# Conv and column attention on one core: negative part and prelu one step later, store waits moved to the first v row, convolution groups after the q, k, v chunks

## The chip, the cores and the metric

The kernel runs on 1 core of one Trainium2 chip. The metric is the device time of one execution in microseconds (us), median of 3 runs; lower is better.

## The reference, cut to what matters

```python
# feature x: 8 x 256 x 160 x 160, float32; IC = 32
q = prelu(bn(conv1x1(x, q_w)), q_alpha)      # the same for k and val
qr = q.transpose(0, 3, 2, 1).reshape(B * W, H, IC)
kr = k.transpose(0, 3, 1, 2).reshape(B * W, IC, H)
att = softmax(matmul(qr, kr), axis=-1)       # one 160 x 160 matrix per image column
branches = []
for w, d in ((d1_w, 1), (d2_w, 3), (d3_w, 5)):
    t = relu(bn(dconv3x3(val, w, dilation=d)))           # 32 channels each
    t = t.transpose(0, 3, 1, 2).reshape(B * W, H, IC)
    branches.append(matmul(att, t))
res = concatenate(branches, axis=0).reshape(B, W, H, 3 * IC)   # mixes the images
out = prelu(bn(conv1x1(res.transpose(0, 3, 2, 1), o_w)) + x, o_alpha)
```

The reshape at the end makes an output image read attended rows of three other images, so the attended rows go through a tensor `attended` in HBM.

## The kernel before, in words

Every engine runs its own program; semaphores order them. The work is float32 throughout. For each of the 8 images there are two stages.

**Rows to q, k, v, t.** 16 chunks (`s`) of 10 image rows are loaded by SyncE (SP) into a ring of three buffers `xa` (chunks 1 to 4 are loaded ahead, into `t_main`); a load is issued when the chunk that last used its buffer has been multiplied. `qkv` (L438) makes q, k and v of a chunk in the four PSUM banks `hi`. ScalarE (ACT) makes the leaky part in `leak_qkv` (L826), VectorE (DVE) adds the bias and takes the maximum in `keep_qkv` (L668). Then 12 convolution groups (`conv`, L460, the list `CONV`) make the three dilated convolutions from `v_img`: groups 0 to 2 are "main" rows 12 to 20 (320 columns), 3 to 5 "rest" (320 columns), 6 to 11 the other main rows (480 columns). A group is 288 matmul records on PE. Each group writes two halves of one bank set (`lo` or `hi`, chosen by `conv_set`), and ACT and DVE keep one half each (`keep_conv`). The table `EARLY` puts groups 0, 1 and 2 behind chunks 11, 12 and 13; the rest follow chunk 15.

**Columns.** 40 steps `u`, each with 4 image columns: `scores` (L507), row maxima on DVE (`row_max`), exponentials on ACT, transposes (`turn_prob`), the product with t (`attend`), division on DVE (`normalise`), and three stores of `obuf` to `attended` from ACT (`store_attended`, L870). For images 3 to 7 (the second loop, variable `k`) each step also projects four rows of an output image: `turn_z` and `project` (L547, L558) on PE, `keep_zc` (L892) on ACT, `residual` (L746) on DVE, `negative_part` (L897) on ACT, which writes `rbuf`, `prelu_out` (L756) on DVE, which reads `rbuf`, and `store_out` (L879), a store issued from ACT. `zbuf`, `xbuf`, `zt` and `zc` have two buffers, `rbuf` has one.

**Last part.** Three output images are projected alone, in a ring of four buffers. The change does not touch it.

`obuf` lies in the memory that `v_img` takes in the other stage, but not in that of `leak`; hence waits on `att_out`, the stores' semaphores, at the start of the rows stage. An engine runs its instructions in the order written. A wait in ACT's program holds up the DMA issues behind it, and the other way round.

## Time and profile before

| | us |
|---|---|
| median of 3 runs | 4235.29 (4230.52 to 4239.51) |
| the profiled execution, its own time | 4244.04 |
| its span | 4242.1 |
| PE busy | 3736.8 (88%) |
| DVE busy | 2317.2 (55%) |
| ACT busy | 1726.9 (41%) |
| POOL busy | 785.1 (19%) |

The span is that of the profiled execution, which the hardware profiler took; 1.9 us lie around it. Busy shares are averages over stages with different limits, so the stages are read apart: the rows stages, the columns of images 0 to 2 (without projection), those of images 3 to 7 (with it), and the last part.

### The profile page before, as it was taken

To read this page: it belongs to the slowest core of one execution; us is meant where nothing else is said; L and a number is where in the kernel's file an instruction comes from. 1 tells how busy PE (TensorE), PEld (TensorE's weight loads), DVE (VectorE), ACT (ScalarE), POOL (GpSimd) and SP (SyncE) were. 2 spreads that over 40 slices of the span, in tenths; PEclk is the share of its full clock that TensorE was granted. 3 is DMA by queue.
4 is the path that set the end of the run, shared out by engine and by line. 5 is a ranking of instruction groups with operands and counts; after the bars stand their busy time and mean duration, and the time that the engine had idled before them with its cause. 6 is when DMAs were issued, how large, how long until landed. Compare 5 with 4: busy or idle time off the path is not lost.

```text
span 4242.1 us, 168578 instructions
## 1 busy us (share of the span) xinstructions
PE 3736.8 (88%) x70112; PEld 2831.7 (67%) x70112; DVE 2317.2 (55%) x4084; ACT 1726.9 (41%) x3365; POOL 785.1 (19%) x669
## 2 busy tenths in 40 slices
PE   7998999899899998999988999889988999887877
PEld 3686478468647886578855788458874688755554
DVE  4254335425433775347752577426764277677777
ACT  3253335325333553235532454324543255444444
POOL 0062025005301331023300233003320033200000
PEclk9999999999999999999999999999999999988799
DMA  7114323511433777347773478616786177699999
GB/s 264 38 56 152 126 55 105 192 53 51 156 126 117 243 242 236 128 151 245 253 245 94 159 244 272 232 53 197 244 277 204 29 233 245 219 352 349 354 343 347
DMA packets 571360, 814.45 MB, mean 192 GB/s; under 512 B 67872, under 2 KB 406784, under 8 KB 570624
## 3 DMA queue, kind: packets, MB, share of 16 engines
q1 hardware_dynamic: 356864, 515.44, 37.9%
q10 hardware_dynamic: 213760, 288.39, 19.3%
q8 instruction: 560, 9.18, 0.9%
q14 instruction: 176, 1.44, 0.1%
HBM read 499.65 MB, written 288.36 MB: 186 GB/s over the span
## 4 chain that ended last, share of the span: by engine, by line
PE 45%; issue 16%; ACTq 10%; ACT 9%; DVE 9%; DMA 8%; DVEq 1%; POOL 0%; SPq 0%; POOLq 0%
PE lo L484 11%; ACTq L877 8%; PE hi L484 8%; PE hi L451 7%; ACT rbuf L901 6%; PE hi L455 5%; PE lo L514 4%; PE hi L618 3%; DVE nmax L720 3%; DMA attended<-obuf 3%; DMA out<-t_main 3%; PE hi L539 2%; ACT prob L888 2%; PE hi L543 2%; DVE t_main L802 2%
## 5 line engine op out<-in xcount | busy, mean ns | idle before, releaser
L888 ACT ACTIVATE prob<-lo,nmax 128x160 f32<-128x160 f32 x1600 | 490.4, 398 | 602.7 <-DVE nmax L720 602.7
L564 PE MATMUL hi<-zc,wout 97*128 97x256 f32 (+1 forms) x2400 | 502.1, 360 | 143.8 <-ACT zc L895 143.8
L564 PEld LDWEIGHTS hi<-zc,wout 97*128 97x128 f32 x2400 | 420.0, 195 | 233.5 <-ACT zc L895 188.4
L759 DVE SCALAR_TENSOR_TENSOR zbuf<-rbuf,unleak,zbuf 128x1280 f32<-128x1280 f32 x200 | 356.5, 1783 | 399.6 <-ACT rbuf L901 399.6
L484 PE MATMUL lo<-v_img,wconv 32*32 32x320 f32 (+8 forms) x16128 | 482.9, 500 | 63.7 <-issue 63.7
L514 PE MATMUL lo<-k_img,qdiag 128*128 128x160 f32 x3200 | 509.3, 307 | 29.5 <-POOL qdiag L392 24.9
L392 POOL TENSOR_TENSOR qdiag<-q_img,signed_quarter 128x640 f32<-128x640 f32 x320 | 519.0, 1623 | 8.5 <-PE lo L514 8.3
L402 POOL TENSOR_TENSOR t_apart<-t_rest,quarter 128x388 f32<-128x388 f32 x320 | 269.0, 841 | 1234.0 <-PE hi L543 1234.0
L514 PEld LDWEIGHTS lo<-k_img,qdiag 128*128 128x128 f32 x3200 | 456.1, 194 | 37.7 <-issue 31.5
L484 PEld LDWEIGHTS lo<-v_img,wconv 32*32 32x32 f32 x16128 | 322.1, 103 | 215.7 <-issue 152.9
L618 PE MATMUL hi<-k_img,wout 96*128 96x320 f32 x960 | 342.8, 508 | 91.2 <-ACT k_img L935 84.8
L834 ACT ACTIVATE leak<-hi,leakbias,alphas 128x400 f32<-128x400 f32 (+1 forms) x384 | 272.2, 712 | 354.9 <-PE hi L451 132.9
L539 PE MATMUL hi<-t_apart,pcol 128*32 128x97 f32 x12800 | 342.5, 254 | 58.7 <-DVE probT L732 43.1
L484 PE MATMUL hi<-v_img,wconv 32*32 32x480 f32 (+8 forms) x11520 | 354.2, 516 | 28.1 <-DVE v_img L682 14.6
L720 DVE TENSOR_REDUCE nmax<-lo 128x3 f32<-128x480 f32 (+1 forms) x640 | 336.3, 566 | 72.2 <-PE lo L514 72.0
L901 ACT ACTIVATE rbuf<-zbuf 128x1280 f32<-128x1280 f32 x200 | 254.4, 1272 | 287.0 <-DVE zbuf L753 219.7
L451 PE MATMUL hi<-xa,wqkv 128*32 128x400 f32 x3072 | 316.9, 534 | 53.1 <-issue 23.8
L539 PEld LDWEIGHTS hi<-t_apart,pcol 128*32 128x32 f32 x12800 | 272.6, 112 | 105.9 <-issue 83.2
L543 PE MATMUL hi<-t_main,probT 128*32 128x97 f32 x12800 | 335.8, 251 | 0.0
L753 DVE TENSOR_TENSOR zbuf<-hi,xbuf 128x512 f32<-128x512 f32 (+1 forms) x600 | 323.6, 591 | 18.7 <-PE hi L564 12.7
L484 PEld LDWEIGHTS hi<-v_img,wconv 32*32 32x32 f32 x11520 | 245.2, 103 | 127.9 <-issue 79.9
L618 PEld LDWEIGHTS hi<-k_img,wout 96*128 96x128 f32 x960 | 198.2, 217 | 187.3 <-DVE t_main L796 88.1
(75 smaller groups left out, 4069.7 us busy)
## 6 DMA issues: line engine op xcount, KB each, us to landing
xa<-x SPq DMA_DIRECT2D x192, 800.0 KB, 7.7
xbuf<-x SPq DMA_DIRECT2D x200, 640.0 KB, 5.5
out<-zbuf ACTq DMA_DIRECT2D x200, 640.0 KB, 4.4
attended<-obuf ACTq DMA_DIRECT2D x960, 80.0 KB
t_main<-x SPq DMA_DIRECT2D x120, 640.0 KB, 10.2
out<-t_main ACTq DMA_DIRECT2D x120, 640.0 KB, 7.7
t_main<-x SPq DMA_DIRECT2D x64, 800.0 KB, 11.2
zt<-attended SPq DMA_DIRECT2D x200, 240.0 KB, 5.5
```

The source lines that it names most:

```text
L392: pool.tensor_tensor(qdiag[:, m].rearrange("c q (g p) -> c q g p", g=G), q_img[:, u, :].rearrange("c (p q) -> c q p", q=NQ).unsqueeze(2).t ...
L451: mm = pe.matmul(bank[IC * g:IC * g + IC, 0:PXQ], wqkv[:, t, n, :], rows[:, :, :, WG * g:WG * g + WG].rearrange("p n r w -> p r n w"), sta ...
L484: mm = pe.matmul(banks[IC * o:IC * o + IC, g, 0:rows * cols].rearrange("p (r w) -> p r w", r=rows)[:, r0:r1, c0:c1], wconv[IC * g:IC * g + ...
L514: mm = pe.matmul(s_ps[n][:, H * a:H * a + H], qdiag[:, m, q, :], k_img[:, u, :], start=True, stop=True)
L539: pe.matmul(pv_ps[IC * g:IC * g + IC, NV * q:NV * q + NV], pcol[:, m, q, :], t_apart[:, m, g, :], start=(q == 0), stop=False)
L543: mm = pe.matmul(pv_ps[IC * g:IC * g + IC, NV * q:NV * q + NV], probT[:, m, q, IC * g:IC * g + IC], t_main[:, WG * g + u, :], start=False, ...
L564: mm = pe.matmul(pr_parts[n][:, f, :], wout[:, 128 * f:128 * f + 128], zc[:, m, y:z], start=True, stop=True)
L618: pe.matmul(tail_pr[2 * n + f][:, 0:2 * W], wout[0:NB, 128 * f:128 * f + 128], ring_zc[:, m % 2, 2 * W * n:2 * W * n + 2 * W], start=True, ...
L720: dve.tensor_reduce(nmax[:, m, a:z], s_ps[n][:, 0:H * (z - a)].rearrange("p (q j) -> p q j", j=H), AX_X, ALU.max, negate=True).then_inc(ma ...
L759: dve.scalar_tensor_tensor(out=z, in0=rbuf[:, :], scalar=unleak[:, 3:4], in1=z, op0=ALU.mult, op1=ALU.add).then_inc(z_done, 1)
L888: act.activation(prob[:, m, q].rearrange("p (n c) -> p n c", n=NQ), s_ps[n][:, H * a:H * a + H].rearrange("p (c n) -> p n c", n=NQ), ACT.E ...
L901: act.activation(rbuf[:, :], zbuf[:, m].rearrange("p t n -> p (t n)"), ACT.Relu, scale=-1.0).then_inc(r_ready, 1)
```

## The change

It edits four things. `EARLY` is empty, so all twelve convolution groups follow chunk 15, and `conv_set` alternates `lo` and `hi` from group 0 on; the chunk that groups 1 and 2 wait for is now 15. The waits on `att_out` leave the start of the rows stage on ACT and DVE; DVE waits for both just before the first write of `v_img`, ACT no more. In a step of the columns with projection, ACT does the negative part of the step before (`u - 1`) directly behind `keep_zc`, and the store of `out` moves behind the exponentials; DVE does the prelu of `u - 1` ahead of the residual of `u`. Step 39 is closed by one more negative part and prelu behind the loop. No instruction of arithmetic and no DMA is added or removed.

```diff
--- before.py
+++ after.py
@@ -36,10 +36,10 @@
 KEPT = 5 * NS
 NXA = 3
 UB = WG // G
-CONV = ([("main", (12, 20), d, 10 + d) for d in range(ND)] + [("rest", None, d, 15) for d in range(ND)]
+CONV = ([("main", (12, 20), d, 10 + 5 * (d > 0)) for d in range(ND)] + [("rest", None, d, 15) for d in range(ND)]
         + [("main", (0, 12), d, 15) for d in range(ND)] + [("main", (20, 32), d, 15) for d in range(ND)])
 NCONV = len(CONV)
-EARLY = {11: 0, 12: 1, 13: 2}
+EARLY = {}
 REST_KEPT = 6
 TAPS = [(1, 1)] + [(kh, kw) for kh in range(3) for kw in range(3) if (kh, kw) != (1, 1)]
 
@@ -86,7 +86,7 @@
 
 
 def conv_set(n):
-    return 0 if n < len(EARLY) else (n - len(EARLY) + 1) % 2
+    return n % 2
 
 
 def build(nc, x, wq, wk, wv, wd1, wd2, wd3, wo, bn_row, bn_col, alpha, out):
@@ -679,6 +679,9 @@
                                 in1=leak[:, n, part].rearrange("p (n w) -> p n w", n=BLK),
                                 op0=ALU.add, op1=ALU.max).then_inc(kept, 1)
                     else:
+                        if s == 0:
+                            for i in (0, 1):
+                                dve.wait_ge(att_out[i], b * (NH * ATT_DMAS * 16) + 16)
                         dve.scalar_tensor_tensor(
                             out=v_img[:, :, :].rearrange("p (n h) w -> p n (h w)", n=BLK)[:, :, RA * VW * s:RA * VW * (s + 1)],
                             in0=bank[:, 0:PXV].rearrange("p (n w) -> p n w", n=BLK), scalar=colbias[:, 2:3],
@@ -703,8 +706,6 @@
             def rows_to_qkvt(b, k=None):
 
                 dve.wait_ge(pv_done, b * NCH + 2)
-                for m in (0, 1):
-                    dve.wait_ge(att_out[m], b * (NH * ATT_DMAS * 16) + 16)
                 if k is not None:
                     dve.wait_ge(pr_done, k * (3 * NCH) + 1)
                 for s in range(NS):
@@ -768,14 +769,16 @@
                     if u + 1 < WG:
                         row_max(U + 1, 1 - m)
                     if k is not None:
+                        if u > 0:
+                            prelu_out(k * NCH + (u - 1), 1 - m)
                         for n in range(len(PR_PARTS)):
                             residual(k * NCH + u, k, u // 2, n, m)
                     turn_rest(U, m)
-                    if k is not None:
-                        prelu_out(k * NCH + u, m)
                     if u > 0:
                         normalise(b, U - 1, (u - 1) // 2, 1 - m)
                 keep_last_tile(b * NCH + (WG - 1), 1)
+                if k is not None:
+                    prelu_out(k * NCH + (WG - 1), 1)
                 normalise(b, b * NCH + (WG - 1), NH - 1, 1)
 
             with dve.Fori(0, LEAD) as b:
@@ -854,8 +857,6 @@
                 act.wait_ge(pv_done, b * NCH + 2)
                 if k is not None:
                     act.wait_ge(pr_done, k * (3 * NCH) + 1)
-                for m in (0, 1):
-                    act.wait_ge(att_out[m], b * (NH * ATT_DMAS * 16) + 16)
                 for s in range(NS):
                     leak_qkv(b, s)
                     if s in EARLY:
@@ -909,14 +910,16 @@
                     if k is not None:
                         keep_zc(k * NCH + u, m)
                         if u > 0:
-                            store_out(k, u - 1, 1 - m)
+                            negative_part(k * NCH + (u - 1), 1 - m)
                     if u + 1 < WG:
                         exponentials(U + 1, 1 - m)
+                    if k is not None and u > 0:
+                        store_out(k, u - 1, 1 - m)
                     if u > 1:
                         store_attended(b, u - 2, m)
-                    if k is not None:
-                        negative_part(k * NCH + u, m)
                 keep_first_tiles(b * NCH + (WG - 1), 1)
+                if k is not None:
+                    negative_part(k * NCH + (WG - 1), 1)
                 store_attended(b, WG - 2, 0)
                 store_attended(b, WG - 1, 1)
                 if k is not None:
```

ScalarE in one step of the columns with projection, before (`zc` is the transposed attended block, `prob` the exponentials, each `attended` row stands for one of three equal DMAs, `rbuf` is the negative part of this step):

```order
L895 ACTIVATE zc<-hi 96x320 [waits z_turned]
L895 ACTIVATE zc<-hi 96x320 [waits zt_turned]
L881 DMA out<-zbuf 128x2x640
L888 ACTIVATE prob<-lo,nmax 128x160 [waits max_done]
L888 ACTIVATE prob<-lo,nmax 128x160 x2
L888 ACTIVATE prob<-lo,nmax 128x160
L877 DMA attended<-obuf 4x32x160
L901 ACTIVATE rbuf<-zbuf 128x1280 [waits z_done,z_added]
```

The same step of ScalarE after the change:

```order
L896 ACTIVATE zc<-hi 96x320 [waits z_turned]
L896 ACTIVATE zc<-hi 96x320 [waits zt_turned]
L902 ACTIVATE rbuf<-zbuf 128x1280 [waits z_done,z_added]
L889 ACTIVATE prob<-lo,nmax 128x160 [waits max_done]
L889 ACTIVATE prob<-lo,nmax 128x160 x2
L889 ACTIVATE prob<-lo,nmax 128x160
L882 DMA out<-zbuf 128x2x640
L878 DMA attended<-obuf 4x32x160
```

The negative part went from the end of the step to behind `zc`, where it is that of the step before, and the store of `out` from ahead of the exponentials to behind them.

VectorE in one step of the columns with projection, before (`nmax` is `row_max`, `zbuf<-hi,xbuf` the residual, `zbuf<-rbuf` the prelu, `rden` the start of `normalise`):

```order
L732 COPY probT<-lo 128x128 [waits pt_done]
L720 TENSOR_REDUCE nmax<-lo 128x3 [waits s_done]
L720 TENSOR_REDUCE nmax<-lo 128x2 [waits s_done]
L753 TENSOR_TENSOR zbuf<-hi,xbuf 128x2x256 [waits pr_done]
L753 TENSOR_TENSOR zbuf<-hi,xbuf 128x2x128 [waits pr_done]
L759 SCALAR_TENSOR_TENSOR zbuf<-rbuf,unleak,zbuf 128x1280 [waits r_ready]
L737 RECIPROCAL rden<-hi 128x5 [waits pv_done]
```

The same step of VectorE after the change:

```order
L733 COPY probT<-lo 128x128 [waits pt_done]
L721 TENSOR_REDUCE nmax<-lo 128x3 [waits s_done]
L721 TENSOR_REDUCE nmax<-lo 128x2 [waits s_done]
L760 SCALAR_TENSOR_TENSOR zbuf<-rbuf,unleak,zbuf 128x1280 [waits r_ready]
L754 TENSOR_TENSOR zbuf<-hi,xbuf 128x2x256 [waits pr_done]
L754 TENSOR_TENSOR zbuf<-hi,xbuf 128x2x128 [waits pr_done]
L738 RECIPROCAL rden<-hi 128x5 [waits pv_done]
```

The prelu stands ahead of the residual instead of behind it, and `normalise` no longer follows it directly.

TensorE behind chunk 11 of a rows stage, before (each `x8` is one k-half of q, k or v; L484 are the convolutions):

```order
L451 MATMUL hi<-xa,wqkv 32x400 x8
L446 REGISTER_ALU
L455 MATMUL hi<-xa,wqkv 32x500 x8
L464 REGISTER_ALU
L484 MATMUL lo<-v_img,wconv 32x320 x16
```

The same place after the change:

```order
L451 MATMUL hi<-xa,wqkv 32x400 x8
L446 REGISTER_ALU
L455 MATMUL hi<-xa,wqkv 32x500 x8
L446 REGISTER_ALU
L451 MATMUL hi<-xa,wqkv 32x400 x8
```

Chunk 12 follows chunk 11 at once; the first convolution group stands behind chunk 15.

## Rows read from the trace of the kernel before

**Rows 1.** Busy time by stretch: us; busy us (instructions) per engine, PEclk, DMA share, GB/s

```profile
1855.50:2171.40 315.90, 282.57 (x4600) 252.65 (x4600) 219.34 (x398) 157.47 (x360) 95.52 (x79) 0.97 0.74 247
...
1600.00:1620.00 20.00, 17.96 (x322) 16.06 (x323) 13.93 (x27) 8.60 (x21) 4.81 (x4) 1.00 1.04 366
...
1664.10:1720.20 56.10, 55.66 (x581) 27.31 (x582) 31.09 (x59) 24.74 (x35) 0.00 (x0) 0.97 0.79 262
```

**Rows 2.** Who waited for whom: us in total, times, longest

```profile
DVE zbuf L759 <- ACT rbuf L901: 399.6, 200, 7.1
...
PE hi L564 <- ACT zc L895: 143.8, 186, 6.2
```

**Rows 3.** Timeline, columns of image 3, 1484 to 1508: start, length, instruction, idle before

```profile
1485.68 1.27 ACT L901 ACTIVATE rbuf<-zbuf 128x1280 f32<-128x1280 f32 x1 [1.17 <-DVE zbuf L753]
...
1486.86 0.58 ACT L868 ACTIVATE probT<-lo 128x512 f32<-128x512 f32 x1
1486.99 1.55 DVE L759 SCALAR_TENSOR_TENSOR zbuf<-rbuf,unleak,zbuf 128x1280 f32<-128x1280 f32 x1 [1.86 <-ACT rbuf L901]
1487.34 0.74 ACT L895 ACTIVATE zc<-hi 96x320 f32<-96x320 f32 x2
...
1488.13 2.44 PE L564 MATMUL hi<-zc,wout 97*128 97x256 f32 x12 [0.89 <-ACT zc L895]
...
1488.70 0.39 ACTq L881 DMA_DIRECT2D out<-zbuf  x1
...
1489.45 1.04 DVE L720 TENSOR_REDUCE nmax<-lo 128x3 f32<-128x480 f32 x2
1490.13 0.68 ACT L888 ACTIVATE prob<-lo,nmax 128x160 f32<-128x160 f32 x2 [2.05 <-DVE nmax L720]
1490.41 1.61 DVE L753 TENSOR_TENSOR zbuf<-hi,xbuf 128x512 f32<-128x512 f32 x3
...
1490.67 0.57 ACTq L877 DMA_DIRECT2D attended<-obuf  x1
...
1492.83 1.27 ACT L901 ACTIVATE rbuf<-zbuf 128x1280 f32<-128x1280 f32 x1 [1.17 <-DVE zbuf L753]
...
1494.13 2.11 DVE L759 SCALAR_TENSOR_TENSOR zbuf<-rbuf,unleak,zbuf 128x1280 f32<-128x1280 f32 x1 [1.86 <-ACT rbuf L901]
...
1503.09 2.44 PE L564 MATMUL hi<-zc,wout 97*128 97x256 f32 x12 [0.92 <-ACT zc L895]
```

**Rows 4.** Timeline of PE, columns of image 3, steps 1 and 2

```profile
1358.68 0.66 PE L522 MATMUL lo<-ident,prob 128*128 128x128 f32 x4
...
1365.31 0.66 PE L522 MATMUL lo<-ident,prob 128*128 128x128 f32 x4
```

**Rows 5.** Timeline of PE, rows stage of image 1, from chunk 11's end

```profile
458.30 3.73 PE L484 MATMUL lo<-v_img,wconv 32*32 32x320 f32 x138
...
469.21 0.79 PE L484 MATMUL lo<-v_img,wconv 32*32 32x320 f32 x22 [3.25 <-issue]
...
492.11 7.01 PE L484 MATMUL lo<-v_img,wconv 32*32 32x320 f32 x288
```

**Rows 6.** Timeline of PE, the same stage, the groups behind chunk 15

```profile
510.00 7.11 PE L484 MATMUL hi<-v_img,wconv 32*32 32x320 f32 x288 [1.82 <-DVE v_img L682]
516.90 1.72 PE L484 MATMUL lo<-v_img,wconv 32*32 32x320 f32 x59
519.05 3.32 PE L484 MATMUL lo<-v_img,wconv 32*32 32x320 f32 x128 [0.43 <-issue]
...
526.78 3.34 PE L484 MATMUL hi<-v_img,wconv 32*32 32x320 f32 x128 [0.53 <-issue]
...
534.80 9.80 PE L484 MATMUL lo<-v_img,wconv 32*32 32x480 f32 x288
```

**Rows 7.** Stores of `out`, columns of image 3: 1400 to 1600, then 1610 to 1650

```profile
DMA to landing us min/median/max: 3.9/4.6/5.2
...
DMA to landing us min/median/max: 4.3/8.0/11.7
```

## The prediction

> **What bounds the kernel now.** I first split the span by stretches [rows 1], since the 88% of PE is an average. A columns stage with projection takes 315.9 us, PE is busy for 282.6 of them, DMA at 0.74, the clock at 0.97 of 2.4 GHz: neither PE nor DMA is full. There are five such stages, so more than a third of the span. Next I asked who waits for whom [rows 2]. VectorE's prelu waits for ScalarE's negative part 200 times, 2.0 us each, and PE's projection waits for `zc` 186 times, 0.77 us each. Such waits can be harmless, so the third view is the timeline of two steps [rows 3]. Read it as a ring:
>
> - the negative part starts at 1485.68, prelu at 1486.99 (1.31 later) and ends at 1488.54;
> - behind it VectorE divides and copies, and the row maxima start at 1489.45 (0.91);
> - the exponentials start 0.68 after that, at 1490.13;
> - the first store of attended rows is issued 0.54 later, at 1490.67, and three issues bring ScalarE to the next negative part at 1492.83 (2.16, or 0.72 each).
>
> 1.31 + 1.55 + 0.91 + 0.68 + 0.54 + 2.16 = 7.15 us, which is the distance of the two negative parts. The next step is longer (its prelu, at 1494.13, takes 2.11 us and not 1.55; GpSimd is busy at that time), so two steps, from the projection at 1488.13 to that at 1503.09, take 14.96, or 7.48 a step. The negative part also stands ahead of `probT` and `zc` (1486.86, 1487.34), for which PE waits with 0.89 idle. So the step is set by a ring of ScalarE and VectorE. PE alone can do it in 6.63: from 1358.68 to 1365.31, a step without such a wait [rows 4].
>
> In the rows stage twelve chunks take 56.1 us, 4.68 each, with DMA at 0.79 [rows 1]. The groups between the chunks are slow: inside group 0 PE stands 3.25 us for nothing but "issue" while chunk loads are in flight. Group 2, with the loads over, runs in 7.0 us [rows 5]. Behind chunk 15, group 3 starts after an idle 1.82 us for `v_img` [rows 6].
>
> **The change, part by part.**
>
> *Negative part and prelu one step later.* Nothing is added to an engine: the same 1.27, 1.55 and 0.39 us rows. The old ring is cut, because prelu no longer stands ahead of the row maxima on which the exponentials wait. A new ring closes through ScalarE's own order. From the start of `probT`: `zc` starts after 0.48 and the negative part, by the spacing of these rows, some 0.64 later, at 1.12; prelu 1.31 later; it ends after 1.55; the store of `out` is issued 0.16 behind it (1488.54 to 1488.70); the first attended store 0.54 later (0.39 and 0.15 between issues); three of these, 2.16; then the next `probT`. Sum 6.84 us [rows 3]. VectorE's sum (copy about 0.3, maxima 1.04, prelu 1.55, residual 1.61, transpose about 0.3, division about 0.9) is 5.7, below it, and PE has 6.63, so the ring with the stores is last. The exponentials lie inside it: they need the maxima at about 1.9 and stand behind the negative part, at 2.4, and run while the sequencer waits for prelu. `zc` is ready 1.3 us after `probT`, ahead of PE's scores' end. Prelu falls later in PE's step than GpSimd's work and should no longer be 2.1 us long. Saving 7.48 - 6.84 = 0.64 a step. I count 34 steps in four stages and 38 in the last, which has no loads for a next image: 174 steps, **-111 us**.
>
> The store of `out` comes later against the residual that overwrites its buffer. Before, from issue (1488.70) to the second residual behind it (1490.41 + 7.81) were 9.5 us. After: a period of 6.84 less the 0.14 by which the residual stands ahead of the issue in a step, 6.7. In the steady steps such a store lands in 4.6, at most 5.2 us [rows 7], so 1.5 us of cover are left. In the last steps, where the loads of the next image's first chunks join (DMA at 1.04 [rows 1]), it takes up to 11.7 [rows 7]: 5 us of stall where there were 2.2, with two or three such stores in a stage. I take 5 us a stage in four stages, **+20**; the bounds are 0 (DMA is the limit there anyway) and +50. These steps keep the rest of their length.
>
> At the end of a stage the last division stands behind a prelu that nothing covers, at most 1.55 us, five times: **+5**.
>
> *Groups behind the chunks.* Before, from group 0's start (458.30) to the end of group 5 (534.80) go 76.5 us [rows 5, 6]. After, four chunks at 4.68 are 18.7 (DMA cannot give them faster, since they now come without a pause; at PE's own pace they would be 17.5). Then come six groups of 320 columns in a row. Groups 3 to 5 show what that is: 288 + 59 = 347 matmuls run until the first "issue" stall, in 8.6 us (510.00 to 518.62), and from there each 128 matmuls take (526.78 - 519.05) / 2 = 3.87, of which the matmuls are busy for 3.3 [rows 6]. 6 x 288 = 1728, less 347, is 10.8 such blocks, 41.8 us; with 8.6 it is 50.4. So 69.1, a gain of 7.4 us. The idle 1.82 goes inside this: the first group waits for chunk 10 only and `lo` is free. Groups 6 to 11 stay as they are. Eight images, **-59 us**. Bounds: if the first stall comes one block earlier and blocks take 4.3, the gain is 2; with no stall at all, six times the 7.0 us of group 2, it is 15.8.
>
> The stall each 128 matmuls, 256 instructions with their weight loads, looks like instruction fetch. The Trainium skill ("Runtime: NRT & Kernel Launch", section "Instruction fetch mechanics") says that instructions come in blocks of 256 and that fetching is mostly hidden behind issue. The trace agrees with the block and not with the hiding. By the rule the sum would have the gain without stalls, by the rows the smaller one.
>
> *The waits on `att_out`.* ScalarE may start `leak` some 2 us earlier. PE has four banks of lead there and is not released by it. VectorE waits in front of the first `v_img`, when the stores have landed. I cost it at **0**; without the cover it would be 2 us in seven images either way.
>
> Sum: -111 + 20 + 5 - 59 = -145. The profiled execution's own 4244.0 becomes 4099; it stands 8.7 above the median, so the median goes from 4235.3 to about **4090**.
>
> **Rivals.**
>
> *PE becomes the bound of the step, or the stalls vanish.* If issuing four stores costs 0.2 us less than I add up, the step is 6.63, a further -37, 4053. If in addition the six groups ran at 7.0 us each, without stalls, 8 x 8.4 = 67 more, 3986; that is the hiding which the Trainium skill's page "Runtime: NRT & Kernel Launch" states, and groups 4 and 5 don't show it.
>
> The Trainium skill ("DMA: Bandwidth & Descriptors", section "Issuing engines are not separate DMA queues") calls the time to initiate a DMA usually small; by it PE would be the bound. Here four issues hold 2.7 of the 6.84 us [rows 3], so the trace speaks against it.
>
> *The columns gain half.* Something I don't see in the ring, such as a wait between prelu and store, or a prelu that still meets GpSimd (2.1 for 1.55), makes the step 7.15: -57 for -111, 4144. With little from the groups too (2 us an image) it is 4187. The old ring added up to 0.01 us, which speaks against a large hidden part.
>
> *The loads starve chunks 12 to 15 and the stalls are worse behind them.* The prefetched instructions may be fewer when the groups come straight after saturated loads. Break-even of this part is reached at 57.8 us for the six groups, blocks of 4.55. Then the sum is -86, 4149.
>
> *Slower.* The store of `out` becomes the ring: issue, landing L, residual 1.61, PE's transposes about 0.7, `zc` and negative part 2.1, prelu 1.55, 0.16, for two steps: 2T = L + 6.1. With L at 4.6 that is 5.4 a step and slack. It passes 6.84 at L = 7.6, and the whole kernel gets slower when T is over 7.48 + 34 / 174 = 7.68, at L = 9.3. Were every store to take 10.5, T would be 8.3 and the time about 4344. For it: up to 11.7 in the last steps. Against it: at 6.84 a step DMA would be at 0.74 x 7.48 / 6.84, some 0.80, not full.
>
> **How the numbers follow.** My forecast, 4070 to 4115, 0.45; PE-bound 0.09 and no stalls 0.03; half the columns' gain, or little from the groups, 0.32; no change 0.03; slower 0.08. The range 4045 to 4180 leaves the two ends out. A measurement of this kernel tells 0.2%, 8 us, from no change. Faster 0.89, same 0.03, slower 0.08.
>
> **What would show it.** In the profile after, in the steady steps: L760 idle before it for ScalarE near 0.2 us a call or its wait turned to PE; two projections 13.7 apart; PE's projection still waiting about 0.2 for `zc`, and ScalarE going from the last store's issue to `probT` without idle. The chunks in one run of 75 us, then groups 0 and 1 with no stall over 1 us and a stall of 0.5 each 128 matmuls up to group 5. Wrong it is if residuals wait for `out` in the steady steps, if the step is over 7.2, or if the stall inside group 1 is 2 us although no load is in flight.

## The result, and the profile after

| | before | after |
|---|---|---|
| median (lowest to highest), 4 runs each | 4237.40 (4230.52 to 4240.90) | 4132.24 (4119.14 to 4138.87) |
| ratio, 95% interval | | 0.975 (0.9723 to 0.9777) |
| the profiled execution, its span | 4244.04, 4242.1 | 4131.93, 4129.9 |

The change takes 105 us off, 2.5%. The prediction was 4090 with 4045 to 4180: the sign and the range hold, the point is 42 us too low. The page of after, its engines and its chain of waits:

```profile
PE 3714.8 (90%) x70112; PEld 2835.7 (69%) x70112; DVE 2267.1 (55%) x4084; ACT 1704.7 (41%) x3365; POOL 776.1 (19%) x669
...
DMA attended<-obuf 11%; PE lo L484 10%; PE hi L484 10%; ACTq L878 9%; PE hi L451 7%; DVE zbuf L760 6%; PE hi L455 4%; PE lo L514 4%; DMA out<-t_main 4%; PE hi L618 4%; ACT rbuf L902 3%; DMA xa<-x 3%; PE hi L539 3%; ACT zc L896 2%; PE hi L543 2%
```

The landing of attended rows (11%) and ScalarE's issues of them (ACTq L878, 9%) are now the first and the fourth item of the chain. The stages tell where the 112 us between the two spans are. A rows stage is counted from its first PE instruction to the first of the columns behind it, a columns stage from its first to its last:

| us, profiled executions | before | after | difference | predicted |
|---|---|---|---|---|
| eight rows stages | 1543.5 | 1480.7 | -62.8 | -59 |
| columns of images 0 to 2 | 540.7 | 541.4 | +0.7 | 0 |
| columns of images 3 to 7 | 1568.3 | 1514.3 | -54.0 | -111 + 20 + 5 = -86 |
| all the rest | 589.6 | 593.5 | +3.9 | 0 |

So the rows stages came as predicted and the columns 32 us short. The windows of after that answer to [rows 1] (a columns stage of image 4, then 100 us of steady steps of image 3, then the six groups behind the chunks of image 1):

```profile
1807.60:2114.00 306.40, 281.87 (x4600) 252.04 (x4600) 208.77 (x398) 153.10 (x360) 93.92 (x79) 0.98 0.77 254
...
1400.00:1500.00 100.00, 96.34 (x1614) 86.36 (x1606) 72.95 (x141) 53.34 (x126) 33.54 (x28) 1.00 0.78 255
463.40:520.00 56.60, 50.94 (x1955) 33.51 (x1956) 9.44 (x8) 9.59 (x7) 0.00 (x0) 1.00 0.06 15
```

The stage is 9.5 us shorter than before with the same 282 us of PE in it, at a granted clock of 0.98 against 0.97 of 2.4 GHz: it is waits that went, not work. DMA is at 0.77, for 0.74 before, and still not full.

Who waits for whom, after (us in total, times, longest), against [rows 2]:

```profile
DVE obuf L742 <- DMA attended<-obuf: 398.8, 212, 6.1
...
PE hi L564 <- ACT zc L896: 85.9, 165, 4.6
DVE zbuf L760 <- ACT rbuf L902: 80.6, 137, 2.1
```

Prelu's wait for the negative part fell from 399.6 to 80.6 us, PE's for `zc` from 143.8 to 85.9. In their place VectorE's division waits for the stores of attended rows, 398.8 us. Before, this line was:

```profile
DVE obuf L741 <- DMA attended<-obuf: 66.9, 35, 4.6
```

One step of ScalarE and VectorE of after, the columns of image 3 (start, length, instruction, idle before), which answers to [rows 3]:

```profile
1459.87 0.60 ACT L869 ACTIVATE probT<-lo 128x512 f32<-128x512 f32 x1 [3.42 <-PE lo L527]
...
1460.37 0.75 ACT L896 ACTIVATE zc<-hi 96x320 f32<-96x320 f32 x2
...
1461.00 1.27 ACT L902 ACTIVATE rbuf<-zbuf 128x1280 f32<-128x1280 f32 x1
...
1462.31 1.55 DVE L760 SCALAR_TENSOR_TENSOR zbuf<-rbuf,unleak,zbuf 128x1280 f32<-128x1280 f32 x1 [0.52 <-ACT rbuf L902]
...
1464.02 0.39 ACTq L882 DMA_DIRECT2D out<-zbuf  x1
...
1464.58 2.37 ACTq L878 DMA_DIRECT2D attended<-obuf  x3
...
1465.57 0.39 SPq L310 DMA_DIRECT2D xbuf<-x  x1
...
1466.99 0.60 ACT L869 ACTIVATE probT<-lo 128x512 f32<-128x512 f32 x1 [3.31 <-PE lo L527]
```

The ring of the prediction, term by term: `zc` 0.50, negative part 0.63, prelu 1.31, its length with the way to the store 1.71, first attended store 0.56, three issues to the next `probT` 2.41. The sum is 7.12, the distance of the two `probT`. Every term is as predicted within 0.02 but the last: 2.41 for 2.16. In the five stages most of the first 34 steps are 7.0 to 7.2 us, with some of 7.4 to 8.0 among them; the mean is 7.14 to 7.20 in each, for the 6.84 of the prediction and 7.44 before.

A second ring is seen where the division waits. The same view, a step later:

```profile
1467.92 0.66 DVE L742 TENSOR_TENSOR obuf<-hi,rden 128x480 f32<-128x480 f32 x1 [2.20 <-DMA attended<-obuf]
...
1472.24 2.32 ACTq L878 DMA_DIRECT2D attended<-obuf  x3
...
1481.88 0.66 DVE L742 TENSOR_TENSOR obuf<-hi,rden 128x480 f32<-128x480 f32 x1 [1.43 <-DMA attended<-obuf]
```

The block divided at 1467.92 is stored from 1472.24 on, behind the last tile, the maxima, the prelu and the store of `out`, and its buffer comes free at 1481.88, 9.64 us after the first of its three issues. Then the next but one division starts: 13.96 us for two steps, 6.98 a step. Both rings lie above 6.84 and close together: here the second made the step from 1467 to 1474 7.6 long.

The rows stage of image 1, PE behind chunk 15, which answers to [rows 5, 6]:

```profile
463.42 7.01 PE L484 MATMUL lo<-v_img,wconv 32*32 32x320 f32 x282
...
471.54 3.23 PE L484 MATMUL hi<-v_img,wconv 32*32 32x320 f32 x128 [0.24 <-issue]
475.28 3.18 PE L484 MATMUL hi<-v_img,wconv 32*32 32x320 f32 x125 [0.51 <-issue]
...
489.66 3.29 PE L484 MATMUL hi<-v_img,wconv 32*32 32x320 f32 x128 [0.70 <-issue]
...
504.58 3.34 PE L484 MATMUL hi<-v_img,wconv 32*32 32x320 f32 x128 [0.91 <-issue]
508.60 3.04 PE L484 MATMUL hi<-v_img,wconv 32*32 32x320 f32 x128 [0.68 <-issue]
512.62 0.65 PE L484 MATMUL hi<-v_img,wconv 32*32 32x270 f32 x5 [0.98 <-issue]
```

From 463.42 to the first 480-column group at 513.14 are 49.7 us; the prediction had 50.4. Behind the first 323 matmuls a stall comes mostly each 128, in a few places only after twice as many, 0.24 to 0.98 us long, through all six groups (up to 1.12 in the other stages), and no stall of 2 to 4 us is left in groups 0 and 1. The chunks took 74.75 us (388.67 to 463.42), 75 was said.

### The profile page after: what moved, and what is told of

It is laid out like the page before. It is cut to its first block, busy times and chain, and to the rows that moved or that the text cites. A ratio compares the mean times of both kernels' runs of the same rounds, so it can differ in the third digit from the quotient of the medians.

```text
span 4129.9 us, 168538 instructions
## 1 busy us (share of the span) xinstructions
PE 3714.8 (90%) x70112; PEld 2835.7 (69%) x70112; DVE 2267.1 (55%) x4084; ACT 1704.7 (41%) x3365; POOL 776.1 (19%) x669
## 4 chain that ended last, share of the span: by engine, by line
PE 45%; DMA 18%; ACTq 11%; DVE 11%; ACT 7%; issue 7%; POOL 0%; SPq 0%; DVEq 0%; POOLq 0%
DMA attended<-obuf 11%; PE lo L484 10%; PE hi L484 10%; ACTq L878 9%; PE hi L451 7%; DVE zbuf L760 6%; PE hi L455 4%; PE lo L514 4%; DMA out<-t_main 4%; PE hi L618 4%; ACT rbuf L902 3%; DMA xa<-x 3%; PE hi L539 3%; ACT zc L896 2%; PE hi L543 2%
## 5 line engine op out<-in xcount | busy, mean ns | idle before, releaser
L564 PE MATMUL hi<-zc,wout 97*128 97x256 f32 (+1 forms) x2400 | 501.3, 360 | 87.5 <-ACT zc L896 85.9
L869 ACT ACTIVATE probT<-lo 128x512 f32<-128x512 f32 x320 | 191.2, 597 | 856.1 <-PE lo L527 528.2
L484 PE MATMUL hi<-v_img,wconv 32*32 32x320 f32 (+7 forms) x13824 | 413.7, 503 | 27.3 <-issue 26.9
L618 PE MATMUL hi<-k_img,wout 96*128 96x320 f32 x960 | 352.7, 520 | 94.3 <-ACT k_img L938 83.3
L742 DVE TENSOR_TENSOR obuf<-hi,rden 128x480 f32<-128x480 f32 x320 | 210.5, 658 | 410.7 <-DMA attended<-obuf 398.8
L484 PE MATMUL lo<-v_img,wconv 32*32 32x480 f32 (+5 forms) x13824 | 412.2, 505 | 25.2 <-issue 24.2
L484 PEld LDWEIGHTS hi<-v_img,wconv 32*32 32x32 f32 x13824 | 283.7, 103 | 141.7 <-issue 84.8
L484 PEld LDWEIGHTS lo<-v_img,wconv 32*32 32x32 f32 x13824 | 279.1, 103 | 147.3 <-issue 92.2
L451 PE MATMUL hi<-xa,wqkv 128*32 128x400 f32 x3072 | 307.8, 519 | 55.0 <-issue 22.2
L760 DVE SCALAR_TENSOR_TENSOR zbuf<-rbuf,unleak,zbuf 128x1280 f32<-128x1280 f32 x200 | 309.9, 1550 | 81.8 <-ACT rbuf L902 80.6
```

What stands on the lines that cost most here:

```text
L451: mm = pe.matmul(bank[IC * g:IC * g + IC, 0:PXQ], wqkv[:, t, n, :], rows[:, :, :, WG * g:WG * g + WG].rearrange("p n r w -> p r n w"), sta ...
L484: mm = pe.matmul(banks[IC * o:IC * o + IC, g, 0:rows * cols].rearrange("p (r w) -> p r w", r=rows)[:, r0:r1, c0:c1], wconv[IC * g:IC * g + ...
L564: mm = pe.matmul(pr_parts[n][:, f, :], wout[:, 128 * f:128 * f + 128], zc[:, m, y:z], start=True, stop=True)
L618: pe.matmul(tail_pr[2 * n + f][:, 0:2 * W], wout[0:NB, 128 * f:128 * f + 128], ring_zc[:, m % 2, 2 * W * n:2 * W * n + 2 * W], start=True, ...
L760: dve.scalar_tensor_tensor(out=z, in0=rbuf[:, :], scalar=unleak[:, 3:4], in1=z, op0=ALU.mult, op1=ALU.add).then_inc(z_done, 1)
```

## The experiments

All were compared with the kernel before on the same chip. Ratios are to it; the change itself has 0.975. "Projecting columns" are the sum of the five stages of images 3 to 7, "rows" that of the eight rows stages, in the profiled execution.

**1. The two halves of the change alone.** `conv_only` is the kernel before with the three edits of the groups (`CONV`, `EARLY`, `conv_set`); `columns_only` is the kernel before with the moved negative part, prelu and store.

> The kernel before with only the convolution groups moved behind the chunks. By the stages of the two traces the rows stages gained 63 us in eight: 4174 plus or minus 8. Rival: part of that comes from the store waits that left ScalarE; then 4185 to 4200.

> The kernel before with only the negative part and prelu moved (convolution groups and store waits as before). By the stages of the two traces (316 to 306 us in four stages, 304 to 291 in the last) the columns gained 54 us: 4183 plus or minus 8. Rival (the parts help each other): if the gain of the columns depends on the other edits, over 4200.

| | median us | ratio | rows | projecting columns |
|---|---|---|---|---|
| conv_only | 4192.51 | 0.9863 (0.9833 to 0.9893) | 1482.7 | 1566.3 |
| columns_only | 4193.19 | 0.9871 (0.9844 to 0.9898) | 1527.0 | 1523.6 |

The product of the ratios is 0.9736, the whole change has 0.975. The halves add up, and each stage moves mainly with its own half. How far the rows stages move by themselves has to be known for what follows: `columns_only` leaves those of the kernel before as they are and has 1527.0 for 1543.5, and `attended_ahead` below leaves those of the change and has 1496.7 for 1480.7. So 15 us in the sum of the rows stages tell nothing, and the 61 of `conv_only` do.

**2. The waits on `att_out` alone.** The kernel before, with those waits moved to the first `v_img` as in the change.

> The kernel before with only the waits for the attended stores moved (off ScalarE, on VectorE to the first write of v_img). Theory: leak starts some 2 us earlier at seven stage starts, but PE has banks enough to run through; nothing changes, 4248 plus or minus 8 against the kernel before of the same chip. Rival (PE is let go earlier): 2 us in seven stages, 14 us less.

4228.58 us, ratio 0.9996 (0.9968 to 1.0024). No effect is seen, as the prediction said; the interval leaves room for 14 us at most.

**3. The store of attended rows ahead of the exponentials.**

```diff
                             negative_part(k * NCH + (u - 1), 1 - m)
+                            store_attended(b, u - 2, m) if u > 1 else None
                     if u + 1 < WG:
                         exponentials(U + 1, 1 - m)
                     if k is not None and u > 0:
                         store_out(k, u - 1, 1 - m)
-                    if u > 1:
+                    if k is None and u > 1:
                         store_attended(b, u - 2, m)
```

> Theory (late stores): after the change the step of the projecting columns is 7.1 to 7.2 us because the three attended stores are issued behind the store of out, which waits for prelu. Two rings go through them: ScalarE's own order (the third issue, then probT, zc, negative part, prelu, store of out, stores), and the landing of the attended stores, 9.6 us, for which VectorE's division waits. With the three stores issued directly behind the negative part, ahead of the exponentials, both rings open; the wait of the division for the attended stores is gone and the step falls to PE's own 6.63 to 6.8. 174 steps times about 0.45: 4050 to 4070 us. Rival 1 (bandwidth): DMA is at 0.78 in these steps and the stores land late whatever their place; then the time stays within 15 us of 4132. Rival 2 (exponentials): they come some 1 us later and PE's transposes wait for them; then over 4132.

4115.34 us, 0.9685 (0.9647 to 0.9722), projecting columns 1487.2, 27 less than after. The expected 4050 to 4070 was missed. The division's wait for attended rows is 61.1 us for 398.8. The residual now waits for the store of `out`: first the waits of this kernel, then its timeline:

```profile
DVE zbuf L754 <- DMA out<-zbuf: 184.0, 105, 7.0
...
DVE obuf L742 <- DMA attended<-obuf: 61.1, 25, 4.6
```

```profile
1466.86 0.39 ACTq L882 DMA_DIRECT2D out<-zbuf  x1
1468.05 1.62 DVE L754 TENSOR_TENSOR zbuf<-hi,xbuf 128x512 f32<-128x512 f32 x3 [1.35 <-DMA out<-zbuf]
```

In the window of 1400 to 1560 us a store of `out` lands in (after, then this kernel):

```profile
DMA to landing us min/median/max: 4.2/4.7/8.2
```

```profile
DMA to landing us min/median/max: 6.7/7.5/9.2
```

This is the "slower" rival of the prediction, the landing of `out` as the ring. By its formula L = 7.5 makes 6.8 a step, above PE's 6.63, and it takes back part of what the freed step gives: half of the steps are 6.63, most others 6.7 to 8.5, and in every stage one or two of the first 34 take 10.3 to 11.2.

**4. The same with the exponentials first:** exponentials, attended stores, then the store of `out` (two lines of the change swapped).

> The attended stores between the exponentials and the store of out, so that they no longer stand behind prelu. Theory (late stores): the division's wait for them goes here too, and the step is 6.7 to 6.9, 4060 to 4090 us. But the store of out is now issued some 1 us later, 5.5 us ahead of the residual that overwrites its buffer, and it lands in 4.9: if residuals wait for out, the step is up to 7.0. Rival 1 (bandwidth): within 15 us of 4132.

4163.88 us, 0.9776 (0.9728 to 0.9824), projecting columns 1531.9, and the residual waits 226.4 us for `out`. No gain over the change is seen: `out` is issued behind the three and lands in 6.9 in the median. The four runs lie far apart, 4130 to 4182, and the profiled one is the longest, so its 1531.9 stands high.

**5. Attended rows stored by SyncE.** In the columns of images 3 to 7 SyncE issues the three stores, between its loads of `zt` and `xbuf`; ScalarE issues only `out`.

```diff
             def load_for_proj(k, v, m, b):
...
+                if v >= 4:
+                    store_attended(b, v - 4, m)
                 sp.wait_ge(z_added, (k * NCH + v) * 3 + 3)
```

> After the change, with the three attended stores of the projecting columns issued by SyncE, between its load of zt and its load of xbuf, and not by ScalarE. Theory (stores stand in each other's way): whichever of the two kinds of store is issued right behind the other on ScalarE's queue lands late (out 4.7 us when it is ahead, 7.5 behind; attended 8.0 and 9.6). Apart, out should land in under 5.5 us, ScalarE's order loses 2.2 us, neither the residual nor the division waits for a store, and the step is 6.63 to 6.8: some 285 us a stage but for the contention at its end, 4040 to 4090 us. Rival (bandwidth): both land late whoever issues them, the step stays at 6.9 to 7.2, 4110 to 4140. Rival (SyncE late): its loads of zt or xbuf come 2 us later and PE or VectorE waits for them.

4101.52 us, 0.9683 (0.9657 to 0.9709), projecting columns 1477.3, 37 less than after. ScalarE's issues were part of the limit. But `out` lands late here too, 7.3 us in the median where under 5.5 was expected, though nothing else is in ScalarE's queue: it is not the queue that makes it late. In the timeline the stores of attended rows start about 1 us ahead of it here, as they start ahead of it in numbers 3 and 4. The division still waits 264.9 us. The gain is in the steady steps alone: the first 34 steps of the four stages with loads at their end sum to 930.3 us for 975.2, the last five of these stages to 225.7 for 204.8. The issues did not get shorter by moving, they only left the ring (count, ns min/median/max, first and last start):

```profile
L307 SPq DMA_DIRECT2D attended<-obuf x68: 562/920/4562, 1399.4 to 1558.0; - x68
```

**6. Three buffers of attended rows.** The change, with `obuf` and the semaphores `att_out` tripled instead of doubled.

> The changed kernel with three buffers of attended rows instead of two, nothing else moved. The division in step v then waits for the stores of step v - 3. Theory 'two limits side by side' (the landing of the attended stores gives 13.96 us per two steps, ScalarE's own order with issues of 0.95 us gives 7.12 a step): the division's 399 us of waits go to under 60, but ScalarE's order stays, steps about 7.05 to 7.15, projecting columns 1495 to 1512 us for 1514.3, kernel 4110 to 4132. Rival 'the landing was the whole limit': steps fall to 6.7 to 6.8, projecting columns about 1440, kernel near 4060.

4138.74 us, 0.9756 (0.9713 to 0.9799). The division's wait is gone, and ScalarE's `probT` holds the step:

```profile
ACT probT L871 <- DVE obuf L744: 563.9, 166, 5.1
...
DVE obuf L744 <- DMA attended<-obuf: 4.1, 9, 0.7
```

Most steps stay at 7.04 to 7.2; projecting columns are 1506.3, 8 us less than after, which the time of the whole kernel doesn't tell from nothing. In the steady steps (the first 34 of four stages and all of image 7) 6 us are gained. So the landing of attended rows is worth some 6 us by itself, and the order of ScalarE with its issues is the first limit. (The line above names the instruction of VectorE that ended last; ScalarE had the issues of L880 ahead of `probT` until then.)

**7. Both.** SyncE stores attended rows, and there are three buffers.

> The changed kernel with the attended stores of the projecting columns issued by SyncE and three buffers of attended rows: neither ScalarE's issues nor the landing of attended rows can hold the step. If what is left of the SyncE version's 1477.3 us is the division's 265 us of waits, the steps are 6.65 to 6.75 throughout and the projecting columns fall to 1440 to 1460, kernel 4065 to 4085. Rival: the waits go over to the landing of out (7.3 us) and of zt at the stage's end, projecting columns 1465 to 1480, kernel within 10 us of 4101.

4091.39 us, 0.9662 (0.9615 to 0.9709), projecting columns 1473.9. PE's own pace of [rows 4] is reached in the first steps of the stages:

```profile
1342.58 0.66 PE L537 MATMUL lo<-ident,prob 128*128 128x128 f32 x4
...
1349.20 0.66 PE L537 MATMUL lo<-ident,prob 128*128 128x128 f32 x4
...
1362.46 0.66 PE L537 MATMUL lo<-ident,prob 128*128 128x128 f32 x4
```

From step 10 on they are 6.6 to 7.7, and image 7 has 6.70 in the mean. The interval overlaps that of number 5, so the third buffer adds nothing that the time tells. What is left are waits for transfers:

```profile
DVE zbuf L769 <- DMA out<-zbuf: 71.0, 81, 1.8
PE hi L570 <- DMA zt<-attended: 60.1, 16, 6.8
```

The second are four steps at the end of each of four stages, where the loads of the next image's chunks join and `zt` is issued by SyncE behind other issues, of which three of attended rows take 4.4 us there; the last five steps of these four stages sum to 230.4 us, for 204.8 after the change.

**8. SyncE's load moved out of ScalarE's issues.** In the timeline of after SyncE issues `xbuf` at 1465.57, inside the second of the three attended issues, and that one takes 0.93. My theory was that the one delays the other. The kernel is number 6, and the load waits for the step's `probT` too:

```diff
                 sp.wait_ge(z_added, (k * NCH + v) * 3 + 3)
+                if v >= 2:
+                    sp.sem_inc(waited, 1)
+                    sp.wait_ge(pa_kept, k * NCH + (LEAD * NCH + v))
```

> The version with three buffers of attended rows, and SyncE's load of xbuf waits in addition until ScalarE has done the probT of the step, so that it is issued behind ScalarE's three stores and not in the middle of them; the load keeps 5 us or more of lead. Theory 'ScalarE's issue of 0.95 us comes from SyncE's issue that begins inside it': the three issues take 2.16 us and not 2.40, steps 6.85 to 6.90 and not 7.05 to 7.15, projecting columns 1506.3 less 0.24 x 174, 1462 to 1475, kernel 4139 less 30 to 45, 4094 to 4110. Rival 'what makes the second issue long is the queue itself, or the other traffic': three issues at 2.40, steps and kernel as without the wait, 1500 to 1512 and 4130 to 4145. A second rival: the issues get short, but out and attended rows land later, as in the version with the stores ahead, and the division or the residual waits again, 1485 to 1500.

4121.13 us, 0.9751 (0.9713 to 0.9789), projecting columns 1518.3. The step is unchanged, most are 7.04 to 7.2; the 12 us over number 6 lie in the last five steps of the stages (214.1 for 199.0). The timeline shows SyncE's load outside, and the three issues as long as before:

```profile
1461.67 2.38 ACTq L883 DMA_DIRECT2D attended<-obuf  x3
...
1464.09 0.60 ACT L874 ACTIVATE probT<-lo 128x512 f32<-128x512 f32 x1 [3.32 <-DVE obuf L747]
...
1464.85 0.39 SPq L315 DMA_DIRECT2D xbuf<-x  x1
```

The theory falls. What it goes with is seen in the length of the issues (count, ns min/median/max, first and last start), here of the first two behind a store of `out` in after, the same two in this kernel, and the three of number 4, where `out` comes behind them:

```profile
L878 ACTq DMA_DIRECT2D attended<-obuf x2: 565/749/933, 1464.6 to 1465.3; - x2
```

```profile
L883 ACTq DMA_DIRECT2D attended<-obuf x2: 592/730/869, 1469.1 to 1469.9; - x2
```

```profile
L878 ACTq DMA_DIRECT2D attended<-obuf x3: 554/555/566, 1457.5 to 1458.9; - x3
```

Of the stores that ScalarE issues, the second attended one takes some 0.9 us (0.57 to 1.12 in the columns of image 3 of after) where a store of `out` was issued directly ahead. Before the change the three follow the exponentials, 2 us after `out`, and take 0.55 to 0.59 each. The order in which they are issued is the one thing that differs between after and number 4. But it is not the only thing that can make an issue long: in number 5 no `out` stands on SyncE, and its median is 0.92 with single ones up to 4.6. What holds an issue up in either place is open.

**9. Smaller chunk loads.** The kernel before, where chunks 12 to 15 of an image load one of five blocks. q, k and v of those rows are computed from old data; the instructions are the same.

> The kernel before; the loads of chunks 12 to 15 fetch one fifth of their bytes (the rest of the buffer keeps older rows, so q, k and v are made of wrong rows there; all instructions stay). Theory (the loads in flight delay the instruction supply): the stalls inside groups 0 and 1 of 2.3 to 4 us go, each group takes 7.0 to 7.5 us, and the stretch from group 0 to group 3 falls from 50 to about 41 us; 4160 to 4175 us. Rival (the stalls come from changing between chunks and groups, or from banks): they stay, and only a wait for chunk loads goes, under 2 us an image.

One run, so without an interval: 4159.50 us; rows 1464.9 for 1543.5. Groups 0 and 1, of which [rows 5] shows a stall of 3.25 us:

```profile
445.73 6.98 PE L485 MATMUL lo<-v_img,wconv 32*32 32x320 f32 x288
...
457.23 4.65 PE L485 MATMUL lo<-v_img,wconv 32*32 32x320 f32 x182
462.63 2.99 PE L485 MATMUL lo<-v_img,wconv 32*32 32x296 f32 x106 [0.75 <-issue]
```

The long stalls belong to the loads in flight. In the eight stages before they are 2.1 to 3.5 us. With a fifth of the bytes they are 0 to 0.75, as behind chunk 15, where the stalls stay as they were.

**10. Group 0 back behind chunk 14.** The change with `EARLY = {14: 0}` and groups 0 and 1 both in `lo`; group 1 still waits until chunk 15 is kept.

> After the change, with group 0 put behind chunk 14 (the chunk loads have landed by then) instead of behind chunk 15, groups 0 and 1 in lo. Theory (instruction supply): PE uses 128 matmuls of a convolution faster than the next 256 instructions come, so any pause with few instructions lets the supply catch up; chunk 15 between groups 0 and 1 gives 4.4 us of it, some 100 matmuls, 3 us a rows stage, 15 to 25 us in all: 4107 to 4117. Rival (the stalls are waits for banks or for v_img): no change, 4132 plus or minus 8.

4142.47 us, 0.9789 (0.9757 to 0.9821), rows 1495.5, 15 more than after, which is no more than the rows stages move by themselves (experiment 1). The expected 15 to 25 us of gain did not come. Group 1, behind chunk 15, waits 2.2 us for `v_img`, in each of the eight stages:

```profile
463.60 7.75 PE L484 MATMUL lo<-v_img,wconv 32*32 32x320 f32 x288
471.29 2.89 PE L451 MATMUL hi<-xa,wqkv 128*32 128x400 f32 x32
474.00 1.95 PE L455 MATMUL hi<-xa,wqkv 128*32 128x500 f32 x16
478.17 2.53 PE L484 MATMUL lo<-v_img,wconv 32*32 32x320 f32 x66 [2.23 <-DVE v_img L685]
```

**11. That, with the wait taken away, on top of number 7.** Group 1 waits for chunk 11 only (`(10, 11, 15)[d]` in `CONV`).

> The same, and convolution group 0 behind chunk 14 again, group 1 in the same banks and waiting only for chunk 11, so that chunk 15 is not held up as in the version with group 0 behind chunk 14 before (1495.5 us of rows stages for 1480.7). If the stalls behind the run of chunks come from the supply of instructions while loads are in flight, the early group takes a stall of 2 to 3 us but gives the loads time, net -3 to +1 us a stage, rows stages 1460 to 1490, kernel -15 to +5 against the version without it. Rival, that only the held chunk 15 made the earlier version slow: rows stages at 1481 minus 8 x 3 from the earlier 1495.5, 1471.

4078.82 us, 0.9629 (0.9591 to 0.9667), rows 1478.7 and projecting columns 1470.0. Group 1 starts behind chunk 15 at once:

```profile
458.30 6.10 PE L499 MATMUL lo<-v_img,wconv 32*32 32x320 f32 x245
464.85 1.51 PE L499 MATMUL lo<-v_img,wconv 32*32 32x320 f32 x43 [0.45 <-issue]
466.29 2.89 PE L466 MATMUL hi<-xa,wqkv 128*32 128x400 f32 x32
469.00 1.96 PE L470 MATMUL hi<-xa,wqkv 128*32 128x500 f32 x16
470.89 6.88 PE L499 MATMUL lo<-v_img,wconv 32*32 32x320 f32 x284
```

Its interval overlaps that of number 7 and not that of the change: it has the lowest time of the study, 1.2% below the change, and most of that is the store by SyncE. Whether the early group adds anything to number 7 isn't shown.

## Why the prediction was right, and where its size was off

**Which resource.** "PE nor DMA is full, a ring of ScalarE and VectorE sets the step" was right: the step fell when the ring was cut, with PE's 282 us a stage unchanged.

**The columns.** The step predicted for this ring is the term that failed: 6.84, measured 7.12 in the timeline and 7.17 in the mean of image 7. Distances between the steps, summed (us): 

| | before | after | difference | predicted |
|---|---|---|---|---|
| the first 34 of the four stages with loads at their end | 1012.3 | 975.2 | -37.1 | -87 |
| the last 5 of these stages | 201.9 | 204.8 | +2.9 | +20 |
| all 39 of image 7 | 291.8 | 279.7 | -12.1 | -24 |
| ahead of the first and behind the last step, five stages | 62.3 | 54.6 | -7.7 | +5 |

The first and the third row are the step, 0.64 in the prediction and 0.27 to 0.31 here (0.04 of the difference because the mean before is 7.44, and I had read 7.48 from two steps); they fall 62 us short, and the other two give 30 of it back. That is luck: two costs that did not come hide half of the error in the ring. Two steps take 14.3 us in the mean, for the 13.7 that the prediction named as its sign. The ring was the right one; one term in it was mis-sized, and one ring beside it was not looked at.

- The three issues were taken at 2.16 us from rows in which the store of `out` stands 2 us ahead [rows 3]. The change puts `out` directly ahead of them, and then they take 2.41. Experiment 6 shows that this order of ScalarE holds the step at 7.04 to 7.2 with no landing in the way, and experiment 8 that it isn't SyncE's issue inside; why the second issue is longer is open.
- I followed the buffer of `out` and not that of attended rows. It was the attended rows' buffer that got tight: 9.64 us from the first issue, 13.96 for two steps. Its price by itself is some 6 us in the steady steps (experiment 6), so it is the smaller part. With the second issue 0.38 shorter it would still stand at some 6.8 a step, no lower than the ring that I counted on.

"Half of the columns' gain" was the rival at 0.32 (step 7.15, 4144), and it is what came: 4132. Its reason, "something I don't see in the ring", was not a wait between prelu and store: prelu takes 1550 ns in the mean after, for 1783 before, as predicted.

**The stores of `out` (+20) and the last division (+5).** The first measures +2.9, the table's second row: at a stage's end the transfers set the pace in both kernels (in image 3 the longest step there is 17.4 before and 14.4 after), so the lower bound of the prediction, that DMA is the limit there anyway, was the better value. The +5 isn't seen; what the stages gain at their two ends was not followed up. The residual's cover shrank in the steady steps as I said, and in after L stays at 4.7. Experiments 3 to 5 show what happens once the attended stores are on their way at the same time: 6.9 to 7.5 us. So the rival "slower" was a true mechanism, which this change doesn't meet and the next one does. Its L of 9.3 for a slower kernel was reached by none of them in the median, only by single stores.

**The groups (-59).** -62.8 in the profiled executions, and the ratio of that half alone is 0.9863 of 4248, 58 us. The stall at each 128 matmuls, 0.43 to 0.53 in [rows 6], is 0.24 to 0.98 in the six groups. The prediction took from the Trainium skill ("Runtime: NRT & Kernel Launch", section "Instruction fetch mechanics") that fetching is mostly hidden. If these stalls are the fetching, which their distance of 256 instructions suggests and no run proves, it is hidden in neither kernel; without stalls the rows stages would have gained 126 us by the prediction's sum, and not 63. Experiment 9 adds what the long stalls of groups 0 and 1 hang on: loads of the image in flight. That these are the instructions' own transfers held up by the loads fits what it shows, and is not proved by it.

**The waits (0).** Experiment 2 bears it out, within its 14 us.

**The sum.** 32 us of the 42 are the columns, by the sums of the stages. 9 are the choice to carry the profiled execution of before (4244.04, 8.7 above the median) over: that of after, 4131.93, stands at its median. The rows stages gave 4 more than said, and the last part and the columns of images 0 to 2 some 5 less, which no edit touches.

## What to carry to other kernels

When an edit moves a DMA issue, take its length from rows with the same neighbour on its queue, and draw the ring of every buffer that a delayed store frees, not only of the store that is moved. When a ring with issues and landings in it is cut, three more may lie within a few per cent behind it: here ScalarE's order (7.12), the landing of attended rows (6.98), the landing of `out`, and only then PE (6.63); one edit at a time buys little, and issuing from an engine that had time to spare bought most. Matmuls put between loads to hide them cost more than they hid here, because PE stood for 2.1 to 3.5 us in each of the first two groups while loads were in flight.

## What the runs showed of the hardware that was not expected

- A store of 80 KB takes ScalarE 0.55 to 0.59 us to issue; as the second behind a store of 640 KB issued directly ahead it takes some 0.9. With SyncE's issue moved away it stays long. Issued from SyncE the same stores take 0.92 in the median, and up to 4.6 (experiment 5). The Trainium skill ("DMA: Bandwidth & Descriptors", section "Issuing engines are not separate DMA queues") calls the time to initiate usually small relative to the DMA itself. That agrees: 0.39 us for a store of `out` that lands in 4.7. It does not say that PE would be the bound, as the prediction read it: three issues of attended rows and the one of `out` are 3 us of a 7.1 us step, and issuing the three from SyncE makes the projecting columns 37 us shorter. The same section says that DMAs started by different engines run on the same DMA engines; experiment 5 fits that, by the 7.3 us of `out` with ScalarE's queue to itself.
- The landing of a store of `out` goes from 4.7 to 7.5 us when stores of attended rows start ahead of it, at a DMA share of 0.78 in both kernels (1400 to 1560 us).
- Loads in flight lengthen PE's stalls inside groups 0 and 1 from 0.75 us or less to 2.1 to 3.5 (experiment 9). What PE waits for there isn't shown.
